# Embedding and attention as one pipeline of steps, with the last batch's routing in two halves

### What is the reference?

```python
h = einsum('bhid,oi,od->bho', x, weighted_sum, weight)         # x: (4, 512, 256, 4)
ln = layernorm(h)
q, k, v = split(ln @ W_qkv + b_qkv)                            # 16 heads of 16
w = softmax(q @ k.T / 4 + slope * minimum(s - t, 0))           # (b, 16, 512, 512)
h = h + (w @ v) @ W_proj + b_proj
xf = layernorm(h)
topv, topi = top_k(xf @ Wr + br, 2); gates = softmax(topv)
rank = cumsum(sel) - sel; keep = rank < 512                    # an expert's rows, in token order
out = gelu(xg @ W1 + b1) @ W2 + b2                             # xg: (8, 512, 256), hidden 1024
h = h + scatter_add(out * gate)
```

### What was edited?

The lists of steps and the loops around them are replaced by one timeline for all four batches without a loop: every item has a step number relative to its batch's first score step, batches are 32 steps apart, and each engine takes the items in that order. Batch 0's embedding comes first; that of batch b + 1 lies among the attention steps of batch b, for batch 1 ten steps earlier than for the others. Embedding and attention share the eight PSUM banks, so maxima and scores have two banks each, with a few exceptions in the first and the last batch. The values of only one batch are kept ahead (`v_next`). Query and key parts are stored in another layout, and a stack is loaded with four transfers in place of twelve. The last batch projects its first half of the channels early, and its rows, routing, choice and scatter go in two halves of two tiles. The first expert's weights are split during the last batch in eight pieces, into the memory of the token weights and the turned parts. The experts' block is the same but for the memory of its weights.

```diff
-LEAD = 26
-MIDDLE = 16
+QK = (0, 2, 1, 3)
...
-def embedding_steps(first, last):
...
-def attention_steps(batch, start, end, first, last):
...
+EARLY = (0, 10, 0, 0)
+
+
+def timeline():
+
+
+
+    act_first, core, second, products = {}, {}, {}, {}
+
+    def put(slot, at, what, n=0):
+        slot.setdefault((at, what.split()[-1] in AHEAD), []).append((what, n))
+
+    for n in range(2 * NT):
+        put(products, 2 * n - 43, "turn_x", n)
+        put(act_first, 2 * n - 42, "x_high", n)
+        put(second, 2 * n - 42, "x_low", n)
+        put(products, 2 * n - 40, "embed", n)
+    for t in range(NT):
+        put(act_first, 4 * t - 37, "h_copy", t)
+        put(second, 4 * t - 37, "stats", t)
+        put(second, 4 * t - 36, "normal", t)
+        put(second, 4 * t - 35, "ln", t)
+    for n in range(2):
+        put(products, 2 * n - 24, "turn_ln", n)
+        put(act_first, 2 * n - 23, "ln_high", n)
+        put(second, 2 * n - 23, "ln_low", n)
+        put(products, 2 * n - 12, "next value", n)
+        put(second, 2 * n - 11, "next value_out", n)
+        put(products, 2 * n - 15, "first value", n)
+        put(second, 2 * n - 14, "first value_out", n)
+    for j in range(4):
+        put(products, 2 * j - 20, "qk", j)
+        put(act_first, 2 * j - 19, "qk_out", j)
+        put(second, 2 * j - 19, "qk_low", j)
+        put(second, 2 * j - 18, "store", j)
+    for g, (load, copy) in enumerate(((-15, -8), (-11, -6), (-8, -4), (0, 4))):
+        put(second, load, "load", g)
+        put(second, copy, "copy_v", g)
+        put(products, 8 * g - 5, "rows", g)
+        put(act_first, 8 * g - 4, "rows_out", g)
+        put(second, 8 * g - 4, "rows_low", g)
+        put(second, 8 * g + 12, "heads_out", g)
+        put(products, 8 * g + 13, "heads", g)
+        put(second, 8 * g + 14, "y", g)
+    for p in range(NA // 2):
+        put(core, p - 13, "max", p)
+    for u in range(NU):
+        put(core, u, "scores", u)
+    for n in range(4 * NG):
+        put(products, 2 * n + 5, "values", n)
+    for k in range(KH):
+        put(second, 2 * k + 5, "last weights_high", k)
+        put(second, 2 * k + 6, "last weights_low", k)
+    put(products, 24, "last turn_y", 0)
+    put(act_first, 25, "last y_out", 0)
+    put(products, 26, "last project_half", 0)
+    put(products, 28, "last project_half", 1)
+    for at, what, n in ((39, "other turn_y", 0), (39, "turn_y", 1), (41, "project", 0), (42, "project", 1),
+                        (47, "other turn_rows", 0), (48, "other turn_rows", 1), (49, "other route", 0),
+                        (51, "other rank", 0), (47, "last turn_half", 0), (48, "last route", 0),
+                        (49, "last turn_half", 1), (50, "last route", 1), (51, "last rank", 0),
+                        (52, "last rank", 1)):
+        put(products, at, what, n)
+    for at, what, n in ((40, "other y_out", 0), (40, "y_out", 1), (45, "row_norm", 0), (45, "row_norm", 1),
+                        (46, "other row_norm", 2), (46, "other row_norm", 3), (48, "other rows_copy", 0),
+                        (49, "other rows_copy", 1), (52, "other gap", 0), (48, "last copy_half", 0),
+                        (49, "last row_norm", 2), (49, "last row_norm", 3), (50, "last copy_half", 1),
+                        (52, "last gap", 0), (53, "last gap", 1)):
+        put(act_first, at, what, n)
+    for at, what, n in ((42, "sum", 0), (43, "other sum", 1), (43, "moments", 0), (44, "moments", 1),
+                        (44, "last sum", 1), (43, "norm", 0), (44, "norm", 1), (50, "other logits", 0),
+                        (51, "other choose", 0), (52, "other gates", 0), (52, "other place", 0),
+                        (53, "scatter", 0), (54, "scatter", 1), (55, "other scatter", 2), (56, "other scatter", 3),
+                        (50, "last logits", 0), (51, "last choose", 0), (52, "last gates", 0),
+                        (52, "last place", 0), (53, "last logits", 1), (54, "last choose", 1),
+                        (55, "last gates", 1), (55, "last place", 1), (56, "last scatter", 2),
+                        (57, "last scatter", 3)):
+        put(second, at, what, n)
+    return act_first, core, second, products
...
+def belongs(what, n, b):
+
+    return {"first": b == 0, "next": b > 0, "other": b < NB - 1, "last": b == NB - 1}.get(what.split()[0], True)
+
+
+def all_steps():
+
     steps = []
-    for step in order:
-        what, n, batch = step.split()
-        if last and batch == "old":
-            steps += [("max", tile, 0) for tile in tiles.get(what, tiles.get(f"{what} {n}", ()))]
-        if not (first if batch == "old" else last):
-            steps.append((what, int(n), int(batch == "new")))
+    slots = timeline()
+    for at in range(-45, NU * (NB - 1) + 60):
+        for slot in slots:
+            found = [(what.split()[-1], n, b) for b in range(NB) for ahead in (False, True)
+                     for what, n in slot.get((at - NU * b + ahead * EARLY[b], ahead), ()) if belongs(what, n, b)]
+            steps += sorted(found, key=lambda item: ORDER[item[0]])
     return steps
...
-        w1_first = [quarter[:, i, :].rearrange("p (c n) -> p c n", c=CH) for i in range(2)]
-        w2_first = [quarter[:, 2 + i, :].rearrange("p (k n) -> p k n", n=C) for i in range(2)]
+        w1_second = [quarter[:, i, :].rearrange("p (c n) -> p c n", c=CH) for i in range(2)]
+        w2_second = [quarter[:, 2 + i, :].rearrange("p (k n) -> p k n", n=C) for i in range(2)]
+        wtok = [sb(f"wtok{i}", [P, XD, CH, C], F32R) for i in range(2)]
+        turned_parts = sb("turned_parts", [P, 4, XD * CH * P], F32R)
+        w1_first = [wtok[i].rearrange("p d c n -> p (d c n)").rearrange("p (c n) -> p c n", c=CH) for i in range(2)]
+        w2_first = [turned_parts[:, 2 * i:2 * i + 2, :].rearrange("p i n -> p (i n)")
+                    .rearrange("p (k n) -> p k n", n=C) for i in range(2)]
...
-        psS = bank[0:3]
...
-                body(-1, embedding_steps(first=True, last=False))
-                then()
-                with engine.Fori(0, NB - 1) as b:
-                    body(b, embedding_steps(first=False, last=False))
-                body(NB - 1, embedding_steps(first=False, last=True))
...
-            bank_x, bank_e, bank_q, bank_l, bank_v = bank[0:2], bank[2:4], bank[4:6], bank[6], bank[7]
...
+        psS, psP, psO, psM, psX, psY = bank[0:2], bank[2:4], bank[4], bank[5], bank[6], bank[7]
...
+        def x_bank(b, n):
+
+            return psM if b == 0 and n % 2 else psX
...
+        def tiles_of(b, n):
+
+            return range(2 * n, 2 * n + 2) if b == NB - 1 else range(NT)
...
+        def max_bank(b, n):
+
+            if b == NB - 1 and n > 5:
+                three = (*psS, psY)
+                return three[(2 * n) % 3], three[(2 * n + 1) % 3]
+            return psP if b == 0 and n in (5, 7, 9, 11) else psS
+
+        def embed_bank(b, t):
+
+            return psO if b == 1 else y_bank(b, t)
+
+        def y_bank(b, n):
+
+            return psP[1] if b == 0 and n % 2 else psY
...
+                        pe.wait_ge(s_done.sem, s_done.at(b, 2 * n - (
+                            3 if b == 0 and 5 <= n <= 12 else 2 if b == NB - 1 and n > 6 else 1)))
...
+                                    pe.wait_ge(p_done.sem, p_done.at(b, 2 * n + side - 2))
...
+                    elif what == "project_half":
+                        pe.wait_ge(y_out.sem, y_out.at(b, 0))
+                        if n == 1:
+                            pe.wait_ge(ranks_out.sem, ranks_out.at(b, -1))
+                        for t in (2 * n, 2 * n + 1):
+                            pe.matmul(project_bank(b, n)[:, (t % 2) * C:(t % 2 + 1) * C],
+                                      yT[:, 0, t * P:(t + 1) * P], wproj[:, 0, :], start=(t % 2 == 0), stop=False,
+                                      skip_group_check=True)
...
+                    elif what == "weights_high":
+                        act.wait_ge(w_loaded[0].sem, w_loaded[0].at(0, 0))
+                        act.wait_ge(v_done.sem, v_done.at(b, 1))
+                        act.activation(piece(w1_first[0], w2_first[0], n), piece(w1_raw, w2_raw, n),
+                                       ACT.Copy).then_inc(first_high, 1)
...
+                        i, first = (n % 2, n // 2 * 2) if b == NB - 1 else (n // 2, n % 2 * 2)
+                        for t in (first, first + 1):
+                            pool.indirect_dma_start(
+                                out=slots[:, :],
+                                out_offset=bass.IndirectOffsetOnAxis(ap=slot_at[:, i, t:t + 1], axis=0),
+                                in_=rows[:, t, :], in_offset=None, bounds_check=E * CAP - 1,
+                                oob_is_err=False).then_inc(scattered, 16)
```

(209 more changed lines are left out.)

1243 lines of the change are left out of this document (542 added, 701 removed).

### Where does the old version spend its time?

How to read it: one execution, slowest core, us unless ns; L and a number is a source line. 1 busy time by engine, 2 the same in 40 slices (tenths; PEclk the granted TensorE clock), 3 DMA queues, 4 the chain that set the end, 5 groups by cost and what they waited for, 6 DMA issues and landing times. The chain is left out here.

```text
span 685.6 us, 13012 instructions
## 1 busy us (share of the span) xinstructions
PE 562.4 (82%) x3869; PEld 389.6 (57%) x3869; DVE 405.1 (59%) x1140; ACT 315.2 (46%) x564; POOL 177.9 (26%) x200
## 2 busy tenths in 40 slices
PE   1989998769878889797778877631999999999992
PEld 1989987423323443243333433320899898989982
DVE  5555455666758667666757661320477677677731
ACT  2143442335757546556557637310443544444350
POOL 0263533210110115011500222452020331233033
PEclk9999999856989968999899989955999999999997
DMA  8766557430131112311231000043343654472222
GB/s 264 192 212 210 205 184 241 149 122 1 49 94 49 33 48 90 89 40 44 77 93 47 31 10 24 31 133 113 107 140 85 160 153 141 90 175 34 54 32 31
DMA packets 49138, 69.83 MB, mean 102 GB/s; under 512 B 7608, under 2 KB 32915, under 8 KB 49104
## 3 DMA queue, kind: packets, MB, share of 16 engines
q1 hardware_dynamic: 38064, 53.13, 25.5%
q0 software_dynamic: 6288, 7.77, 6.4%
q10 hardware_dynamic: 4752, 8.52, 3.4%
HBM read 46.10 MB, written 23.72 MB: 102 GB/s over the span
## 5 line engine op out<-in xcount | busy, mean ns | idle before, releaser
L289 DVE CUSTOM_DVE_ANT_0 masked<-bank,rel 128x512 bf16<-128x512 f32 x256 | 167.0, 688 | 77.5 <-PE bank L280 70.1
L958 ACT ACTIVATE probs<-bank 128x512 f32<-128x512 f32 x256 | 138.7, 594 | 106.5 <-PE bank L866 105.3
L280 PE MATMUL bank<-stacks 54*128 54x512 f32 x256 | 72.0, 559 | 42.2 <-DVE top_score L289 33.6
L1437 POOL DMA_INDIRECT out_dram<-given,taken x32 | 50.5, 1579 | 161.9 <-DVE given L1383 154.6
L280 PEld LDWEIGHTS bank<-stacks 54*128 54x128 f32 x256 | 26.5, 203 | 110.9 <-DVE top_score L289 79.3
L1330 ACT ACTIVATE act_raw<-bank,b1T 128x512 f32<-128x512 f32 x64 | 43.7, 688 | 78.4 <-PE bank L181 56.6
L1370 DVE TENSOR_TENSOR hidden<-act_raw,hidden 128x512 fp32r<-128x512 f32 x64 | 44.1, 691 | 59.0 <-ACT hidden L1338 59.0
L879 PE MATMUL bank<-probs,v_aug 128*32 128x512 f32 x512 | 75.8, 669 | 0.1
L866 PE MATMUL bank<-stacks 56*128 56x512 f32 x256 | 69.0, 530 | 0.0
L1142 POOL TENSOR_TENSOR m_rows<-m_raw,m_rows 4x512 fp32r<-4x512 f32 x16 | 20.2, 1265 | 141.6 <-ACT m_raw L949 141.6
L862 PE MATMUL bank<-rel_fold,ident_fold 64*128 64x128 bf16 x512 | 42.8, 241 | 4.1 <-ACT probs L958 3.1
(11 more groups left out here) (166 smaller groups left out, 1206.6 us busy)
## 6 DMA issues: line engine op xcount, KB each, us to landing
stacks<-parts SPq DMA_DIRECT2D x192, 64.0 KB, 2.1
x_tiles_in<-in_x_dram SPq DMA_DIRECT2D x16, 512.0 KB, 5.4
parts<-qk_part ACTq DMA_DIRECT2D x32, 256.0 KB, 2.3
w_raw_even<-in_L_ffn_W_dram SPq DMA_DIRECT2D x6, 1024.0 KB, 7.4
x_tiles_in<-in_L_ffn_W_dram SPq DMA_DIRECT2D x5, 1024.0 KB, 4.9
h_and_ln<-in_L_ffn_W_dram SPq DMA_DIRECT2D x5, 1024.0 KB, 7.4
slots<-empty SPq DMA_DIRECT2D x8, 520.0 KB, 6.5
taken<-slots SPq DMA_DIRECT2D x8, 520.0 KB, 3.7
```

The costliest lines, as they stand in the source:

```text
L280: pe.matmul(psS[(k + side) % 3][:, :], q_stack[deep, g, pair, t * P:(t + 1) * P], k_stack[deep, g, pair, :], start=True, stop=True).then_i ...
L289: dve.tensor_tensor_reduce(masked[k % 3][:, :], psS[k % 3][:, :], rel[:, first:first + T], 1.0, LOWEST, ALU.add, ALU.max, top_score[g % 2] ...
L958: act.activation(probs[n // GH % 2][:, hd, n % 2, :], psP[(2 * k + i) % 3][:, :], ACT.Exp, scale=slope[g * GH + hd]).then_inc(p_done.sem, 1)
L1437: pool.indirect_dma_start(out=out[:, :], out_offset=bass.IndirectOffsetOnAxis(ap=taken[i][:, s, TOKEN:TOKEN + 1].bitcast(U32), axis=0), in ...
```

### What were the times without the change?

| | us |
|---|---|
| median of 3 runs | 691.21 |
| lowest and highest run | 687.79, 692.3 |
| the profiled execution | 687.42 |
| span of the profiled execution | 685.6 |
| TensorE busy | 562.4 (82%) |
| VectorE busy | 405.1 (59%) |
| ScalarE busy | 315.2 (46%) |
| GpSimd busy | 177.9 (26%) |
| first product of the embedding starts at | 18.59 |

### What was expected?

The prediction took TensorE's work as the limit in attention, with VectorE and ScalarE below it. From 691 us it took 13 us for the clock, net, and 8 us for the tail: 670 us, between 646 and 696 us.

### Faster or slower?

Faster: a run takes 4.0% less time than it did.

| | before | after |
|---|---|---|
| median, us | 689.5 (4 runs) | 661.67 (4 runs) |
| lowest and highest, us | 683.16, 692.3 | 655.25, 664.94 |
| profiled execution: time, span, us | 687.42, 685.6 | 655.25, 653.5 |
| mean granted TensorE clock of it | 0.909 | 0.930 |
| first exponential starts, us | 147.78 | 82.54 |

The ratio of after to before is 0.9597, with a 95% interval from 0.9494 to 0.9701: 4% faster. The profiled execution of after is also its fastest one; another at a clock of 0.911 had a span of 663.1 us. So the two spans differ by 32.1 us, and the medians by 27.8 us.

What follows compares the result with a forecast made beforehand.

Steps and rivals of the forecast that it cites:

- The sum: Whole kernel: 691 us less 13 us from a denser TensorE at a higher clock and 8 us from the tail gives 670 us.
- 442 us for the new end: End of attention: scores from near 85 us, then 286 us and 71 us of steps; 2 us later than before.
- Scores begin near 85 us: Lead: 18 us until batch 0's first product, 33 us of embedding, about 35 us for queries, keys, stacks and maxima.
- Three quarters of the embedding are added to 96 steps, 0.87 us of TensorE a step, 2.76 us in all: Attention's 96 steps with embedding: three quarters of about 112 us added to 1.89 us of TensorE a step.
- 8% of stalls on top: Attention's 96 steps with embedding: stalls raise 2.76 us to 2.98 us a step, so 286 us.
- The last 32 steps take 71 us: Attention's last 32 steps, without added embedding, stay at about 2.2 us each.
- Attention ends no earlier but for a higher clock, which gives 15 us: Attention: ends at 442 us, 2 us later; a denser TensorE's higher clock saves 15 of 242 us, 13 us net.
- The tail is shorter by 8 us: Behind attention: halving the last routing hides half of eight scatters of 0.99 us and some of the chain.
- Two banks each in place of three, and TensorE taking its work in order, could make each step wait for the one before, at 3.4 us a step: Attention's 96 steps: strongest way to slower, taking 326 us, kernel about 710 us; chance of slower 0.15.

### Why was the prediction right in time, and where its steps missed?

The forecast was 670 us, between 646 and 696 us, and faster. The kernel takes 661.67 us, 4% less than the 689.5 us of before (95% interval of the ratio: 0.9494 to 0.9701).

**The main cause: the embedding of three batches now runs largely in time in which TensorE was waiting.** Up to the last exponential TensorE is busy for 356.5 us before the change and for 356.2 us after it, but the stretch went from 432.3 to 405.3 us: 75.8 us of idle time became 49.1 us. With the last batch's routing put back in one piece, which leaves the program up to there as it is, the stretch took 412.8 us in an execution with a lower mean clock (0.93 against 0.95): TensorE was busy for 363.7 us, and idle for 49.1 us again. With the embedding, queries, keys and values of batches 1 to 3 left out (their attention ran on the data of batch 0), the kernel took 626.83 us, so these three cost 34.8 us in the pipeline (29.2 us up to the last exponential of the profiled executions), where three quarters of the old embedding stretch of 113.5 us are 85.1 us. Attention's steps themselves did not become cheaper: they took 284.5 us before, 295.7 us in the new kernel without those embeddings, and 298.4 us with all embedding put in front of attention.

The balance up to the last exponential, from the profiled executions: the three embeddings went from 85.1 to 29.2 us, which gains 55.9 us; attention by itself went from 284.5 to 295.7 us, which gives back 11.2 us; what is left of the lead went from 147.8 - 85.1 = 62.7 to 80.4 us, which gives back 17.7 us. That leaves 27.0 us. The lead with one batch alone is a chain of waits: TensorE is busy for 48.7 of its 80.4 us. With batch 1's embedding products in it as well it took 82.5 us, so these cost it 2.1 us.

That the time came out near is in part luck. The sum made the 96 steps with embedding 34 us too long, and it took off 13 us for a higher clock and 8 us for a tail that gave 5.1 us. It also put the end of the old attention at 440 us, the edge of its window, where the last exponential ends at 432.3 us: its 442 us for the new end were 10 us later than that, and the runs have 27.0 us earlier.

Point by point:

- *Scores begin near 85 us*: right. The first exponential starts at 82.54 us, although the lead holds batch 1's embedding products too.
- *Three quarters of the embedding are added to 96 steps, 0.87 us of TensorE a step, 2.76 us in all*: this step failed. TensorE is busy for 71.8 + 86.2 + 76.6 = 234.6 us in these steps, 2.44 us each, against 1.91 us in the same steps before (183.5 us in 96): 0.53 us were added. Half of the embedding products, 192 of 384, had run before the first exponential, batch 1's in gaps of batch 0's chain; with batch 1 not moved ten steps forward 145 had. The 96 steps took 251.9 us where 286 us were forecast.
- *8% of stalls on top*: right. The 251.9 us are 7.4% above the 234.6 us.
- *The last 32 steps take 71 us*: right, 70.9 us.
- *Attention ends no earlier but for a higher clock, which gives 15 us*: this failed in its first half. Attention ended 27.0 us earlier, and idle time fell by 26.7 us. The clock's effect was there: the mean granted clock of the 128 steps was 0.96, where it was 0.89, and the four large groups of attention products, by busy time, were shorter by 259.6 - 243.2 = 16.4 us. The other groups up to the last exponential were longer by about as much, the embedding products by 114.0 - 110.6 = 3.4 us and those for queries, keys and values by 73.2 - 67.1 = 6.1 us, so the busy time did not fall. The lead's clock is a small part of that: it is 0.88 between 16 and 82.5 us, where the dense embedding stretch had 0.98, and the 192 embedding products there took 58.4 us against 55.6 us for the 192 among the steps. What made the other groups longer is not shown. Busy times of groups overlap, so these differences are not time by themselves, and no run shows what the clock alone is worth.
- *The tail is shorter by 8 us*: 5.1 us between the profiled executions. With the last batch's routing put back in one piece the tail was 40.1 us, against 40.4 us before the change and 35.3 us after it. So the halves give 4.8 us.
- *Two banks each in place of three, and TensorE taking its work in order, could make each step wait for the one before, at 3.4 us a step*: the waits are there, and they did not decide. Without the three embeddings TensorE waited 46.3 us for maxima, where it was 27.8 us with three banks. With them it is 14.6 us: the products of the embedding stand between. That the banks alone make the 46.3 us was not tried: the order of the steps changed too.

The first of the three embedding products of parts after, up to the first exponential and in the 96 steps behind it (count, then busy us and mean ns; the other two have 64 each as well):

```profile
L195 PE MATMUL bank<-wtok,turned_parts 128*128 128x256 f32 x64 | 20.2, 316 | 4.7 <-DVE turned_parts L953 4.7
L195 PE MATMUL bank<-wtok,turned_parts 128*128 128x256 f32 x64 | 19.7, 308 | 0.0
```

The groups of attention products before, from the page (busy us and mean ns before the second bar):

```profile
L280 PE MATMUL bank<-stacks 54*128 54x512 f32 x256 | 72.0, 559 | 42.2 <-DVE top_score L289 33.6
L879 PE MATMUL bank<-probs,v_aug 128*32 128x512 f32 x512 | 75.8, 669 | 0.1
L866 PE MATMUL bank<-stacks 56*128 56x512 f32 x256 | 69.0, 530 | 0.0
L862 PE MATMUL bank<-rel_fold,ident_fold 64*128 64x128 bf16 x512 | 42.8, 241 | 4.1 <-ACT probs L958 3.1
```

And after, where the maxima's product L677 fell from 559 to 507 ns a piece, while the first one for the scores, L691, was busy for 42.8 us as before:

```profile
L677 PE MATMUL bank<-stacks 54*128 54x512 f32 x256 | 65.5, 507 | 23.7 <-DVE top_score L1000 19.6
L724 PE MATMUL bank<-probs,v_aug 128*32 128x512 f32 x512 | 70.4, 624 | 0.1
L695 PE MATMUL bank<-stacks 56*128 56x512 f32 x256 | 64.5, 490 | 0.0
L691 PE MATMUL bank<-rel_fold,ident_fold 64*128 64x128 bf16 x512 | 42.8, 227 | 9.7 <-ACT probs L889 9.6
```

The clock in the lead of after, in two windows between 24 and 40 us, where TensorE is busy for 10.1 of 16 us and the mean granted clock (the third number from the end) lies between the two levels, 0.5 (1.2 GHz) and 1.0 (2.4 GHz):

```profile
24.00:32.00 8.00, 5.37 (x24) 5.20 (x24) 2.72 (x6) 2.44 (x5) 4.65 (x6) 0.61 0.36 59
32.00:40.00 8.00, 4.68 (x19) 3.42 (x19) 2.69 (x5) 2.78 (x5) 3.14 (x6) 0.71 0.00 0
```

The tail's timeline after (start us, us, engine, line), the first scatter, the one behind the fourth, and the fetch:

```profile
425.74 1.08 POOL L1166 DMA_INDIRECT slots<-rows,slot_at  x1 [8.67 <-DVE slot_at L1093]
...
430.96 0.97 POOL L1166 DMA_INDIRECT slots<-rows,slot_at  x1 [0.30 <-issue]
...
440.60 0.38 SPq L1235 DMA_DIRECT2D taken<-slots  x1
```

And before:

```profile
458.01 1.07 POOL L1172 DMA_INDIRECT slots<-rows,slot_at  x1 [7.43 <-DVE slot_at L1049]
...
463.23 0.97 POOL L1172 DMA_INDIRECT slots<-rows,slot_at  x1 [0.30 <-issue]
...
472.73 0.37 SPq L1243 DMA_DIRECT2D taken<-slots  x1
```

The first scatter starts 20.4 us behind the last exponential, where it was 25.7 us. The train of eight takes 10.0 us in both, so the halves win by starting the train earlier, while the second half is still being chosen; they don't hide scatters as the prediction put it.

The Trainium skill, on the page "Perfetto Trace Analysis", section "Optimization Strategy", says that where the most-contended engine changes over time, interleaving the regimes may improve performance. In this case's trace the engine does not change: TensorE is the busiest in both stretches, 106.1 of 113.5 us in the embedding and 238.5 of 284.5 us in attention. What differs is how long it waits, and interleaved the three embeddings cost 34.8 us in place of 85.1 us. The same page, section "Matmuls", advises that independent groups of matmuls rotate through different PSUM banks so that their eviction overlaps the next group's products. The 46.3 us of waits for maxima with two banks, against 27.8 us with three, are in line with it, though no run here changed the banks alone.

### What carries over to other kernels?

Before merging two stages, add the busy time of the engine that limits them and compare its idle time; what merging won here was idle time, and a step's waits for another engine are the slots that take the new work. Count where each item really runs in program order: what is early in the order can fill the lead rather than the steps. A stage taken out of the program altogether tells what it costs in the pipeline, and that is a cleaner price than putting it back in series, where it also loses its old schedule.

### What did the runs show of the hardware?

Eight scatters in a row were issued by GpSimd every 1.28 us (0.97 us each and 0.30 us between) in both kernels. The first fetch of the next block came 4.7 to 4.8 us after the last one's end (434.80 + 0.98 to 440.60 us after, 467.06 + 0.97 to 472.73 us before: 4.8 and 4.7 us). The runs of one kernel spread with the granted clock: spans of 653.5, 658.3, 661.4 and 663.1 us came with mean clocks of 0.930, 0.925, 0.921 and 0.911.
